# Sixteen graphs as straight code instead of an engine loop, with K projected ahead of Q for the first graph

## What was changed

The loop and the tail behind it become one Python loop, so that each engine's program holds 16 bodies and every wait has a constant value; the increments of `pool_passed`, `dve_passed` and `sp_passed` are gone. For the first graph alone, K is projected before Q, in the order of its column halves (banks 4, 6, 5, 7). Its parts go to `k0_hi` and `k0_lo`, which lie where `v_sb` and `oT` come later, so the copies of V wait for the K stacks, and the Q stacks, which used to overwrite K's parts, no longer do. The queue stacks each half of K when it is ready, then the first pair of Q, and issues the adjacency loads 1 to 3 between the two pairs of Q. GpSimd prepares the first bias row ahead of its small weight operations.

```diff
+        k0_hi = at("k0_hi", m + 52 * KB, [P, CT, N], F32R)
+        k0_lo = at("k0_lo", m + 60 * KB, [P, CT, N], F32R)
+        FIRST_K = (4, 6, 5, 7)
...
-                for dst, src in ((wq, W_qT), (wk, W_kT), (wv, W_vT)):
+                for dst, src in ((wk, W_kT), (wq, W_qT), (wv, W_vT)):
...
             load_adj(0, 0, 0)
             load_weights()
+            for half in range(NH):
+                sp.wait_ge(qk_hi.sem, qk_hi.at(0, CT * (half + 1)))
+                sp.wait_ge(qk_lo.sem, qk_lo.at(0, CT * (half + 1)))
+                stack_k(0, k0_hi, k0_lo, half)
+            sp.wait_ge(qk_hi.sem, qk_hi.at(0, 8))
+            sp.wait_ge(qk_lo.sem, qk_lo.at(0, 8))
+            stack_q(0, 0, 0)
             for i in range(1, NP):
                 load_adj(0, 0, i)
-            sp.wait_ge(qk_hi.sem, qk_hi.at(0, 8))
-            sp.wait_ge(qk_lo.sem, qk_lo.at(0, 8))
-            for half in range(NH):
-                stack_k(0, 0, half)
-            sp.wait_ge(k_stacked.sem, k_stacked.at(0, NH * STACK))
-            for pair in range(2):
-                stack_q(0, 0, pair)
+            stack_q(0, 0, 1)
             sp.wait_ge(we_steps, 9)
             shift = [nc.sync.value_load(side[0:1, h:h + 1], min_val=0, max_val=N) for h in DMA_HEADS]
-            with sp.Fori(0, B - 2, 2) as b:
-                batch(b, 0, True)
-                batch(b + 1, 1, True)
-            batch(B - 2, 0, True)
-            batch(B - 1, 1, False)
+            for b in range(B):
+                batch(b, b % 2, b < B - 1)
...
-                pool.sem_inc(pool_passed)
...
-                        dve.sem_inc(dve_passed)
...
+            act.wait_ge(k_stacked.sem, k_stacked.at(0, NH * STACK))
+            project_v(0)
...
-            for k in range(8):
-                project(0, k, (wq, wk)[k // 4])
+            for k in FIRST_K:
+                project(0, k, wk)
+            for k in range(4):
+                project(0, k, wq)
```

More of the change, by code:

```diff
@@ L229, in gnn_stack_kernel @@
         consts = sem("consts")
-        pool_passed = sem("pool_passed")
-        dve_passed = sem("dve_passed")
-        sp_passed = sem("sp_passed")
         w1_hi_done = sem("w1_hi_done")
@@ L355, in load_adj, with stack_k @@
                 sp.dma_start(rows(adj_n[v], i), adj_t[b][:, 2 * i:2 * i + 2, :]).then_inc(adj_in[i].sem, 16)
-            def stack_k(b, v, half):
+            def stack_k(b, hi, lo, half):
                 for r in range(G):
-                    for part, src in enumerate((k_hi[v], k_lo[v], k_hi[v])):
+                    for part, src in enumerate((hi, lo, hi)):
                         sp.dma_start(ks[HD * part:HD * (part + 1), half, r::G, :].bitcast(F32),
@@ L380, in batch @@
                     sp.wait_ge(sided.sem, sided.at(b, 3 * t + 3))
-                    sp.sem_inc(sp_passed)
                     for i, h in enumerate(DMA_HEADS):
@@ L408, in batch @@
                     sp.wait_ge(qk_lo.sem, qk_lo.at(b + 1, 8))
-                    stack_k(b + 1, 1 - v, 0)
+                    stack_k(b + 1, k_hi[1 - v], k_lo[1 - v], 0)
                     for i in range(NP // 2):
@@ L412, in batch @@
                     sp.wait_ge(h_ps.sem, h_ps.at(b, CT * NH))
-                    stack_k(b + 1, 1 - v, 1)
+                    stack_k(b + 1, k_hi[1 - v], k_lo[1 - v], 1)
                     sp.wait_ge(k_stacked.sem, k_stacked.at(b + 1, NH * STACK))
@@ L454, in _ @@
             nc.gpsimd.memset(nhalf, -0.5).then_inc(consts, 1)
[L455 to L460, removed]
             def norm_root(b, l, half):
@@ L584, in _ @@
                 step(0, 0, 0)
[L585 to L589, removed]
+            pool.wait_ge(weights_in, 16 * WEIGHT_DMAS)
+            nc.gpsimd.tensor_tensor(w_ns[:, :, 1, :], w_ns[:, :, 1, :], w_ns[:, :, 0, :], ALU.add).then_inc(consts, 1)
+            nc.gpsimd.tensor_scalar(one_eps, eps_bc, 1.0, 1.0, ALU.mult, ALU.add).then_inc(consts, 1)
+            pool.wait_ge(consts, 3)
+            nc.gpsimd.tensor_scalar(diag_eps, ident, one_eps[:, 0:1], 0.0, ALU.mult, ALU.add).then_inc(consts, 1)
+            for b in range(B):
+                batch(b, b % 2, b < B - 1)
         @block.scalar
@@ L726, in _ @@
             transpose_x(0)
-            project(0, 0, q_hi[0])
-            project(0, 4, k_hi[0])
-            project_v(0)
+            for i, k in enumerate(FIRST_K):
+                act.wait_ge(qk_ps.sem, qk_ps.at(0, i + 1))
+                nc.scalar.activation(k0_hi[:, k // 2 - 2, (k % 2) * HALF:(k % 2 + 1) * HALF], bank[k], ACT.Copy)\
+                    .then_inc(qk_hi.sem, 1)
+            for k in range(4):
+                act.wait_ge(qk_ps.sem, qk_ps.at(0, 4 + k + 1))
+                nc.scalar.activation(q_hi[0][:, k // 2, (k % 2) * HALF:(k % 2 + 1) * HALF], bank[k], ACT.Copy,
+                                     scale=q_scale[:, k // 2:k // 2 + 1]).then_inc(qk_hi.sem, 1)
             act.wait_ge(weights_in, 16 * WEIGHT_DMAS)
             nc.scalar.activation(w1_hi, w1_raw, ACT.Copy).then_inc(w1_hi_done, 1)
[L732 to L736, removed]
+            act.wait_ge(k_stacked.sem, k_stacked.at(0, NH * STACK))
+            project_v(0)
+            for b in range(B):
+                batch(b, b % 2, b < B - 1)
         @block.vector
@@ L974, in _ @@
             transpose_x(0)
-            project(0, 0, q_hi[0], q_lo[0])
-            project(0, 4, k_hi[0], k_lo[0])
-            project_v(0)
+            for i, k in enumerate(FIRST_K):
+                dve.wait_ge(qk_hi.sem, qk_hi.at(0, i + 1))
+                cols = slice((k % 2) * HALF, (k % 2 + 1) * HALF)
+                nc.vector.tensor_tensor(k0_lo[:, k // 2 - 2, cols], bank[k], k0_hi[:, k // 2 - 2, cols].bitcast(F32),
+                                        ALU.subtract).then_inc(qk_lo.sem, 1)
+            for k in range(4):
+                dve.wait_ge(qk_hi.sem, qk_hi.at(0, 4 + k + 1))
+                cols = slice((k % 2) * HALF, (k % 2 + 1) * HALF)
+                nc.vector.scalar_tensor_tensor(q_lo[0][:, k // 2, cols], bank[k], q_scale[:, k // 2:k // 2 + 1],
+                                               q_hi[0][:, k // 2, cols].bitcast(F32), ALU.mult, ALU.subtract)\
+                    .then_inc(qk_lo.sem, 1)
             dve.wait_ge(weights_in, 16 * WEIGHT_DMAS)
@@ L980, in _ @@
             nc.vector.tensor_tensor(w1_lo, w1_raw, w1_hi.bitcast(F32), ALU.subtract).then_inc(w1_lo_done, 1)
[L981 to L985, removed]
+            dve.wait_ge(k_stacked.sem, k_stacked.at(0, NH * STACK))
+            project_v(0)
+            for b in range(B):
+                batch(b, b % 2, b < B - 1)
         @block.tensor
```

## What the kernel has to compute

```python
# x: (16, 1024, 256), adj: (16, 1024, 1024)
# layer 0
q, k, v = h @ W_q.T, h @ W_k.T, h @ W_v.T            # 8 heads of 32
scores = einsum('bhid,bhjd->bhij', q, k) / sqrt(32) + adj * W_e[h]
scores = where(adj != 0, scores, -inf)
x = layernorm(x + (softmax(scores) @ v) @ W_o.T)
# layer 1
xn = layernorm(x) * gamma + beta
L = eye - rsqrt(d_out) * adj * rsqrt(d_in)
x = layernorm(x + softplus(xn @ W_self + (L @ xn) @ W_neigh))
# layer 2
h = layernorm(x) * ln_gamma + ln_beta
x = layernorm(x + x + relu((adj @ h) @ W_rel + b_rel + h @ W_root))
# layer 3
h = relu(((1 + eps) * x + adj @ x) @ W1 + b1)
x = layernorm(x + h @ W2 + b2)
```

## The kernel as it stood

| what | value |
|---|---|
| median of three runs | 4996.24 us |
| the profiled execution's own time | 4995.11 us |
| its span | 4992.9 us |
| PE (TensorE matmul) busy | 4771.5 us, 96% |
| DVE (VectorE) busy | 3244.1 us, 65% |
| ACT (ScalarE) busy | 2720.9 us, 54% |
| POOL (GpSimd) busy | 2386.7 us, 48% |
| chain that ended last, PE's share | 88% |
| stacks of K (`ks`), issue to landing | 2.5 us median |
| instruction fetches, both queues | 7.87 MB |

### One profiled run, no edit

How to read it: one execution, slowest core, us unless ns; L and a number is a source line. 1 busy time by engine, 2 the same in 40 slices (tenths; PEclk the granted TensorE clock), 3 DMA queues, 4 the chain that set the end, 5 groups by cost and what they waited for, 6 DMA issues and landing times.

```text
span 4992.9 us, 116935 instructions
## 1 busy us (share of the span) xinstructions
PE 4771.5 (96%) x43520; PEld 3923.6 (79%) x43520; DVE 3244.1 (65%) x6560; ACT 2720.9 (54%) x5634; POOL 2386.7 (48%) x2138
## 2 busy tenths in 40 slices
PE   7999999999999999999999999999999999999998
PEld 5778777787778877788777878777787777888777
DVE  5749567494674947649376583865838558395673
ACT  5719357293662836628265382753827448284471
POOL 6427274372743617336183461824618255282551
PEclk8999999999999999999999999999999999999999
DMA  5132041320413204132041321303213031130410
GB/s 154 53 89 82 10 135 46 91 80 9 139 41 93 78 16 134 39 98 82 20 126 35 103 77 36 114 31 110 70 44 111 27 113 67 48 110 22 121 50 9
DMA packets 202373, 363.70 MB, mean 73 GB/s; under 512 B 26672, under 2 KB 127792, under 8 KB 201776
## 3 DMA queue, kind: packets, MB, share of 16 engines
q1 hardware_dynamic: 201776, 355.84, 23.1%
HBM read 104.08 MB, written 16.78 MB: 24 GB/s over the span
## 4 chain that ended last, share of the span: by engine, by line
PE 88%; DVE 4%; ACT 3%; issue 2%; POOL 2%; SPq 1%; DMA 0%; DVEq 0%; POOLq 0%; ACTq 0%
PE psum L1096 20%; PE psum L1073 10%; PE psum L1053 9%; PE psum L993 8%; PE psum L992 8%; PE psum L991 8%; PE psum L1226 4%; PE psum L1011 4%; PE psum L1137 4%; PE psum L1166 2%; PE psum L1152 2%; PE psum L999 2%; ACT xn L664 1%; ACT adjT_hi L622 1%; POOL rstd L475 1%
## 5 line engine op out<-in xcount | busy, mean ns | idle before, releaser
L808 DVE CUSTOM_DVE_ANT_0 row<-psum,row,we_neg 128x1024 f32<-128x1024 f32 x1024 | 1306.4, 1277 | 62.4 <-issue 23.4
L630 ACT ACTIVATE row<-row,neg_max 128x1024 f32<-128x1024 f32 x1024 | 1173.1, 1146 | 112.0 <-DVE neg_max L808 109.0
L1096 PE MATMUL psum<-ident,row 128*128 128x128 f32 x8192 | 1112.5, 280 | 8.6 <-ACT row L630 5.7
L1096 PEld LDWEIGHTS psum<-ident,row 128*128 128x128 f32 x8192 | 939.2, 143 | 189.6 <-issue 113.8
L528 POOL COPY row<-adj_sided 128x1024 f32 x768 | 786.3, 1045 | 241.6 <-PE psum L1096 220.8
L469 POOL TENSOR_SCALAR var_e<-mv 128x4 f32<-128x4 f32 x128 | 25.1, 196 | 1711.3 <-DVE mv L846 1711.3
L1053 PE MATMUL psum<-ks,qs 96*128 96x512 f32 x2048 | 737.9, 443 | 69.9 <-DVE neg_max L808 47.4
L818 DVE COPY pT<-psum 128x512 f32<-128x512 f32 x1024 | 703.9, 687 | 101.3 <-PE psum L1096 100.5
L640 ACT ACTIVATE pT<-psum 128x512 f32<-128x512 f32 x1024 | 598.8, 585 | 98.6 <-PE psum L1096 98.1
L991 PE MATMUL psum<-z_lo,adjT_hi 128*128 128x256 f32 x2048 | 600.1, 293 | 0.0
L993 PE MATMUL psum<-z_hi,adjT_lo 128*128 128x256 f32 x2048 | 579.7, 283 | 0.0
(11 more groups left out here) (124 smaller groups left out, 7383.1 us busy)
## 6 DMA issues: line engine op xcount, KB each, us to landing
row<-adj_sided SPq DMA_DIRECT2D x256, 512.0 KB, 3.2
adj_n<-in_adj_dram SPq DMA_DIRECT2D x64, 1024.0 KB, 7.3
x<-in_x_dram SPq DMA_DIRECT2D x32, 1024.0 KB, 6.2
ks<-k_hi SPq DMA_DIRECT2D x256, 128.0 KB, 2.5
qs<-q_hi SPq DMA_DIRECT2D x512, 64.0 KB, 2.6
ks<-k_lo SPq DMA_DIRECT2D x128, 128.0 KB, 2.5
qs<-q_lo SPq DMA_DIRECT2D x256, 64.0 KB, 2.0
out_dram<-y_out SPq DMA_DIRECT2D x32, 512.0 KB, 3.5
```

The lines of the kernel that those rows point to most:

```text
L630: nc.scalar.activation(row[:, u % ROW_SLOTS, :], row[:, u % ROW_SLOTS, :], ACT.Exp, scale=-1.0, bias=neg_max[:, u:u + 1], accum_out=row_su ...
L808: nc.vector.tensor_tensor_reduce(row[:, n % ROW_SLOTS, :], score_pair(n), row[:, n % ROW_SLOTS, :], we_neg[:, n % H:n % H + 1], 3e38, ALU. ...
L1096: last = nc.tensor.transpose(pT_bank(k)[:, i * P:(i + 1) * P], row[:, u % ROW_SLOTS, j * P:(j + 1) * P], ident)
```

## Expected

The prediction took TensorE to bound the kernel inside a graph (96% of the span), with nothing changing there. From 4996.2 us it took 21.5 for straight code, 8.5 for the start and 1 for markers: 4965 us, range 4957 to 4974.

## Timing with the edit

Run time went down by 1.2%.

The changed kernel took 4935.7 us (median of four runs, 4930.64 to 4943.11) against 4996.15 us: a ratio of 0.988, 95% interval 0.987 to 0.989, that is 60 us less where 31 us were forecast. The four runs and the mean clock granted to TensorE in each go together: 4943.11 us at 0.982, 4937.85 at 0.983, 4933.56 at 0.984, 4930.64 at 0.985; the kernel before had 0.978. The profiled execution is the slowest of the four.

What follows compares the result with a forecast made beforehand.

Steps and rivals of the forecast that it cites:

- The loop returns: At the loop's ends: each of six returns costs about 3.4 us, so straight code saves 21 to 22 us.
- The rival: Instruction streams run dry once per graph: all fifteen intervals take 310.5 us, kernel about 5017 us; slower was given 0.02.
- The start: Before the first graph: with K first, the sync queue's stacking starts 9.9 us earlier; 8 to 9 us saved.
- the term for the markers: Throughout the graphs: dropping the marker increments adds perhaps 1 us of gain, since graphs 14 and 15 have them too.

## Afterwards

### Why the prediction was right in direction and half the size

**The loop returns were right.** The prediction read 3.4 us for each of six returns from intervals of 310.5 against 307.1 us, some 21 us. The kernel before with straight code alone took 4973.8 instead of 4996.7 us, 23 us less, and the stretches around the returns make 19.4 of it; the rest is what other stretches won and lost. In the trace of before, over a return, VectorE stands 3.9 us ahead of its first score row without waiting for anything that the profile shows ("issue"), and TensorE waits 4.3 us for the maximum of that row; inside a pass it waits 1.9 (us in total, times, longest; a return, then a turn inside a pass):

```profile
PE psum L1053 <- DVE neg_max L808: 4.3, 1, 4.3
DVE row L808 <- issue: 3.9, 1, 3.9
```

```profile
PE psum L1053 <- DVE neg_max L808: 1.9, 1, 1.9
```

The Trainium skill, page "Runtime: NRT & Kernel Launch", section "Instruction fetch mechanics", says that a taken branch breaks the sequential fetching of instructions and can stall. The traces fit that, though they do not show the fetch itself: only the intervals over a return were long. With straight code TensorE waits 1.9 us at the turn from graph 1 to 2 as well, so sixteen straight bodies brought no new stall. The rival, streams that run dry in every graph for 5017 us, did not come.

**The start was right in the trace and little in the time.** Forecast were 8 to 9 us; the third score row, which waits for the queue's last DMA, started 7.1 us earlier, at 58.46 instead of 65.57. Between the two straight kernels that still have their markers, one with the old start and one with the new, the medians differ by 1.3 us only, less than their spread of about 7 us. In those two traces the same row starts 9.2 us earlier, at 59.84 instead of 69.05, but from it to the same row of the last graph takes 5.1 us longer (4609.5 against 4604.4). So what the earlier start is worth in the kernel's time is not shown.

**The step that failed is the term for the markers, put at 1 us.** The markers are the `*_passed` increments, for which nothing waits. The prediction said that nothing inside a graph changes, and gave as the reason for 1 us that the straight graphs at the end, at 307.1 us, had the markers too. That shows that waits on registers cost nothing that can be seen; it says nothing of the markers, since no graph of the kernel before was without them. Putting all of them back into the changed kernel cost 37 us (4935.7 to 4972.5); putting back only the two that lie ahead of VectorE's row moments and of GpSimd's root cost 33 us (4969.1). So of the 60 us, by the medians of whole kernels, some 23 go with straight code and some 37 with the markers, which had been put at 1.

**The main cause of the extra gain is TensorE's clock between layers 1 and 2, which those two markers held down.** They lie on the chain to the normalised rows that TensorE waits for, and make its wait 2.05 us instead of 1.84. In the kernel before, the granted clock fell from 2.4 to 1.2 GHz behind this wait in each of the first fifteen graphs, and the eight `w_rel` matmuls behind it took 6.55 us in one of them, against 3.69 at the full clock. Without the markers it fell in six of fifteen. The stretch from the first `w_rel` matmul to the transposes of the next graph's x, summed over fifteen graphs, went from 266.0 to 231.4 us; with the two markers back it was 263.2. Of the 31.8 us that they add there, the longer wait itself is about 3 us (15 times 0.2); the rest goes with the halved clock, which came back in all fifteen graphs. That the clock and not the wait costs the time was tried from the other side: in the kernel before, with markers and loop left as they were, 14 useless matmuls put into that wait brought a row of `w_rel` from 493 to 381 ns in the mean and the kernel from 4996.7 to 4979.1 us.

**Part of this gain was given back.** Where the half-clock stretches (1.2 GHz) between layers 1 and 2 went, others came at the start of layer 1: that stage, from its first transposes to its first aggregation, rose from 258.9 to 270.6 us over fifteen graphs in the changed kernel, with a half-clock stretch in seven of fifteen graphs that had none there before. The trace of before could have shown where the time lay, though not what the markers do to it: every graph had a granted clock of 0.50 behind a wait of 2 us, and the prediction never read the clock by stretches, only the busy share of 96%.

**What stays open.** Why the clock falls behind one wait and not behind the next is not settled, and the wait's length alone does not decide it: it was 1.84 to 1.85 us in every graph of the changed kernel, the six with a halved clock and the nine without, and with straight code alone three of fifteen graphs kept the full clock behind 2.05 to 2.06 us. With all markers back, too, two of fifteen were spared. Which of the two markers does more was not tried, nor was a loop without any markers. The Trainium skill, page "TensorE: Matmul & The Clock Gate", Part 1, says that the gate follows how busy the engine has been recently, and that what it watches runs free of the kernel's start, so that the place of a change varies from run to run. The changed kernel's four runs fit that: they spread over 12.5 us, each with its clock. The kernel before repeats its pattern in every pass of the loop and spreads less, 0.8 us in four runs and 4.9 in nine others; no run here shows why.

### What to carry to other kernels

Read the granted clock stretch by stretch before calling a TensorE-bound kernel's graphs fixed: a halved clock behind a wait of about 2 us turned 0.2 us on other engines into as much as 3 us in a graph. An instruction that does nothing but stand on the chain to such a wait can cost what it does to the clock, and not its own 0.1 us alone. And a row that every part of a kernel shares cannot show what its removal is worth; find a stretch without it, or give the term a wide range.

### What the runs showed of the hardware that was not expected

An increment of a semaphore between two instructions of VectorE held the second back by some 0.12 us (19.2 us of idle time ahead of 128 groups of moments with it, 4.4 without).

Filling one idle stretch with work did not remove the halved clock from the graph but moved half of the loss: 32.1 us won at the filled place, 16.7 lost at another, where the code was the same.
